# Attention scores from three products of rounded parts of q and k, and chosen-key scores from two fp32 passes

**Trace summary.** The page is one execution under the profiler, slowest core; times in us unless marked ns, Lnnn a source line. Parts: engine busy times, 40 slices in busy tenths (PEclk is TensorE's granted clock), DMA queues, the critical chain, the costliest instruction groups (busy, mean ns, idle before and its releaser), DMA issues. The chain is left out here.

```text
span 4616.5 us, 94772 instructions
## 1 busy us (share of the span) xinstructions
PE 4319.5 (94%) x28214; PEld 3308.5 (72%) x28214; DVE 3325.4 (72%) x7728; ACT 3201.3 (69%) x6955; POOL 1820.3 (39%) x2790
## 2 busy tenths in 40 slices
PE   3579999999999999999999969999999999999997
PEld 3457777777777777777777758887888788778877
DVE  6647777777777777777777757777777877787761
ACT  3457777777777777777777757676766677767752
POOL 1117776777767776777677730000000000000000
PEclk8679999999999999999999989999999999999999
DMA  4460000000000000000000000000000000000006
GB/s 120 121 189 24 20 23 21 24 18 24 21 22 23 20 23 21 24 19 23 22 22 23 20 26 0 0 0 19 0 0 0 19 0 0 0 1 0 0 30 190
DMA packets 205990, 132.93 MB, mean 29 GB/s; under 512 B 22257, under 2 KB 193121, under 8 KB 205921
## 3 DMA queue, kind: packets, MB, share of 16 engines
q1 hardware_dynamic: 196304, 129.79, 9.8%
q10 hardware_dynamic: 9616, 2.31, 0.3%
HBM read 80.41 MB, written 51.64 MB: 29 GB/s over the span
## 5 line engine op out<-in xcount | busy, mean ns | idle before, releaser
L1057 DVE TENSOR_REDUCE at_nmax<-psum 128x2 f32<-128x256 f32 (+1 forms) x1024 | 562.9, 550 | 514.4 <-PE psum L1321 514.4
L1319 PE MATMUL psum<-at_qk 128*128 128x256 f32 (+1 forms) x2048 | 913.0, 527 | 6.6 <-ACT at_prob L1169 0.3
L1178 ACT ACTIVATE at_high<-psum 128x256 f16<-128x256 f32 (+1 forms) x1024 | 513.1, 501 | 369.4 <-PE psum L1336 369.4
L1722 DVE TENSOR_TENSOR mo_h_low<-mo_h,mo_h_high 128x1024 fp32r<-128x1024 f32 x512 | 628.4, 1227 | 191.9 <-ACT mo_h_high L1632 181.9
L1169 ACT ACTIVATE at_prob<-psum,at_nmax 128x128 f32<-128x128 f32 (+1 forms) x2048 | 752.2, 427 | 1.7 <-DVE at_nmax L1057 1.6
L1630 ACT ACTIVATE mo_h<-psum,mo_bias 128x512 f32<-128x512 f32 x1024 | 682.4, 700 | 82.9 <-PE psum L1897 50.6
L1604 POOL TENSOR_TENSOR mo_fresh_mv<-mo_fresh_var,mo_minus_half 128x4 f32<-128x4 f32 x63 | 63.6, 1009 | 1558.1 <-DVE mo_fresh_var L1771 1558.0
L1065 DVE SCALAR_TENSOR_TENSOR at_low<-psum,at_high 128x256 f16<-128x256 f32 (+1 forms) x1024 | 567.5, 554 | 90.9 <-ACT at_high L1178 43.8
L1336 PEld LDWEIGHTS psum<-eye,at_prob 128*128 128x128 f32 x3072 | 367.6, 141 | 229.6 <-issue 126.9
L1336 PE MATMUL psum<-eye,at_prob 128*128 128x128 f32 x3072 | 502.8, 273 | 0.0
L1639 ACT ACTIVATE mo_yT<-psum,mo_b 128x512 f32<-128x512 f32 x256 | 176.8, 690 | 403.7 <-PE psum L1906 400.2
(11 more groups left out here) (241 smaller groups left out, 10131.8 us busy)
## 6 DMA issues: line engine op xcount, KB each, us to landing
d_o<-at_o SPq DMA_DIRECT2D x128, 128.0 KB, 1.9
fi_o<-d_o SPq DMA_DIRECT2D x16, 1024.0 KB, 5.9
d_vs<-se_vals SPq DMA_DIRECT2D x8, 1056.0 KB, 6.1
at_vsel<-d_vs SPq DMA_DIRECT2D x128, 66.0 KB, 1.8
at_qk<-d_kvT SPq DMA_DIRECT2D x64, 128.0 KB, 2.1
d_ks<-se_keysT SPq DMA_DIRECT2D x8, 768.0 KB, 6.4
at_ksel<-d_ks SPq DMA_DIRECT2D x128, 48.0 KB, 1.7
tk_x<-x SPq DMA_DIRECT2D x8, 512.0 KB, 5.4
```

Of the source, the lines that this page charges most:

```text
L1057: nc.vector.tensor_reduce(nmax[:, u, :], S[u % 2][:, 0:2 * unit_keys(u)].rearrange("p (a k) -> p a k", a=2), AX.X, ALU.max, negate=True).t ...
L1178: nc.scalar.activation(high[:, u % 2, 0:n], PT[u % 2][:, 0:n], ACT.Copy, scale=WEIGHT_SCALE).then_inc(high_ready, 1)
L1319: nc.tensor.matmul(out, qk[:, h, t * P:(t + 1) * P], qk[:, base:base + h + 2:h + 1, 0:n], start=True, stop=False)
L1722: nc.vector.tensor_tensor(hs[1][:, e % 2, tiles], h[:, tiles], hs[0][:, e % 2, tiles], ALU.subtract).then_inc(h_low[k], 1)
```

**Timings so far.**

| what | value |
|---|---|
| time, median of 3 runs (lowest to highest) | 4614.74 us (4612.84 to 4618.07) |
| time of the profiled execution | 4618.3 us |
| its span | 4616.5 us |
| busy over the span: TensorE, weight loads, VectorE, ScalarE, GpSimd | 94%, 72%, 72%, 69%, 39% |
| busy from 1900 to 2200 us, inside the attention stage: TensorE, VectorE, ScalarE | 294.97, 222.10, 230.97 us of 300 |
| waits from 700 to 2500 us: transposes of heads (L1304) for ScalarE's copy (L1194) | 34.4 us, 97 times |
| granted TensorE clock from 1900 to 2200 us | 1.00 |

**Task.**

```python
q = jnp.concatenate([q_nope, q_rope], axis=-1)          # 16 heads x 96
k1 = jnp.concatenate([k_nope, jnp.broadcast_to(k_rope, (B, N_HEAD, T, ROPE_D))], axis=-1)
...
a1 = _attn(q, k1, v1, causal=True)
a2 = _attn(q, ks, vs, causal=False)                     # 32 chosen keys
a3 = _attn(q, kw, vw, causal=True)
out = g[:, 0] * a1 + g[:, 1] * a2 + g[:, 2] * a3
...
x = x + attention(xn) + experts(xn)                     # x: 32 x 256 x 128, fp32
```

**Patch.**

`qk` becomes two fp32r tiles, a rounded part (`qk[0]`) and the rest (`qk[1]`). ScalarE copies each transposed head into the rounded part; a new VectorE subtraction, `head_low`, makes the rest from PSUM, and it is this one that now raises `heads_ready`. The latent shared by the heads is no longer loaded into `qk` by a DMA but split by VectorE from `latT`, twice per batch row. A unit's scores are three fp32r products in place of one fp32 product. The scores of the chosen keys are two fp32 passes, one over each part of q. Before the attention stage the semaphores of the earlier stages are cleared and freed, with a barrier of all engines.

```diff
-    qk = sb("at_qk", [P, QUAD + 2 * STEP, T])
+    qk = [sb(f"at_qk_{k}", [P, QUAD + 2 * STEP, T], F32R) for k in ("high", "low")]
...
-                if renew:
-                    sp.wait_ge(s_ps, UNITS * (i + 1))
-                    load_shared(b + 1, g % 2)
...
+            def split_shared(b, s):
+
+                wait(dve, s_ps, UNITS * (QUADS * b - 1 + s) if isinstance(b, int) else UNITS * QUADS * b - UNITS * (1 - s))
+                dve.wait_ge(tok_in, 32 * (b + 1))
+                slot = SHARED + STEP * s
+                nc.vector.tensor_copy(qk[0][:, slot, :], latT[:]).then_inc(shared_high, 1)
+                dve.wait_ge(shared_high, 2 * b + s + 1)
+                nc.vector.tensor_tensor(qk[1][:, slot, :], latT[:], qk[0][:, slot, :],
+                                        ALU.subtract).then_inc(shared_ready[s], 1)
+
+            def head_low(q, s, h):
+
+                dve.wait_ge(heads_high, QUAD * q + h + 1)
+                pair = slice(h, h + SHARED + STEP * s + 2, SHARED + STEP * s + 1)
+                nc.vector.tensor_tensor(qk[1][:, pair, :], HM[h].rearrange("p (a n) -> p a n", a=2), qk[0][:, pair, :],
+                                        ALU.subtract).then_inc(heads_ready, 1)
...
                     if u == 5:
                         chosen_back(i)
+                    if u >= 4 and not last:
+                        head_low(i + 1, 1 - s, u - 4)
+                    if u == 7 and g >= 2 and more(i):
+                        split_shared(b + 1, g % 2)
...
-                step = SHARED + STEP * s + 1
-                nc.scalar.activation(qk[:, h:h + step + 1:step, :], HM[h].rearrange("p (a n) -> p a n", a=2),
-                                     ACT.Copy).then_inc(heads_ready, 1)
+                pair = slice(h, h + SHARED + STEP * s + 2, SHARED + STEP * s + 1)
+                nc.scalar.activation(qk[0][:, pair, :], HM[h].rearrange("p (a n) -> p a n", a=2),
+                                     ACT.Copy).then_inc(heads_high, 1)
...
-                nc.tensor.matmul(out, qk[:, h, t * P:(t + 1) * P], qk[:, base:base + h + 2:h + 1, 0:n], start=True,
-                                 stop=False)
+                for j, k in ((0, 0), (0, 1), (1, 0)):
+                    nc.tensor.matmul(out, qk[j][:, h, t * P:(t + 1) * P], qk[k][:, base:base + h + 2:h + 1, 0:n],
+                                     start=(j == 0 and k == 0), stop=False)
...
-                for h in range(QUAD):
-                    last = nc.tensor.matmul(M[1][h * KEEP:(h + 1) * KEEP, 0:T], ksel[:, h * KEEP:(h + 1) * KEEP],
-                                            qk[0:HD, h, :], start=True, stop=True)
+                for n, part in enumerate(qk):
+                    for h in range(QUAD):
+                        last = nc.tensor.matmul(M[1][h * KEEP:(h + 1) * KEEP, 0:T], ksel[:, h * KEEP:(h + 1) * KEEP],
+                                                part[0:HD, h, :].bitcast(F32), start=(n == 0), stop=(n == 1))
...
+            nc.clear_and_free_semaphores(st.sems)
+            nc.all_engine_barrier()
             attention(nc, a, st, ctx)
```

More of the change, by code:

```diff
@@ L80, in sem @@
     def sem(name):
-        return ctx.enter_context(nc.semaphore(name))
+        st.sems.append(nc.alloc_semaphore(name))
+        return st.sems[-1]
     tmp = ExitStack()
@@ L861, in attention @@
     tok_in = sem("at_tok_in")
-    shared_in = [sem(f"at_shared_in{s}") for s in range(2)]
+    shared_high = sem("at_shared_high")
+    shared_ready = [sem(f"at_shared_ready{s}") for s in range(2)]
     in_split = sem("at_in_split")
@@ L880, in attention @@
     k_roped = sem("at_k_roped")
+    heads_high = sem("at_heads_high")
     heads_ready = sem("at_heads_ready")
@@ L944, in load_inputs @@
                 sp.dma_start(latT[:], st.d_kvT[ds(b, 1)].rearrange("b c n -> c (b n)")).then_inc(tok_in, 16)
-            def load_shared(b, s):
-                sp.dma_start(qk[:, SHARED + STEP * s, :], st.d_kvT[ds(b, 1)].rearrange("b c n -> c (b n)"))\
-                    .then_inc(shared_in[s], 16)
             def load_ksel(q):
@@ L979, in _ @@
             load_inputs(0)
-            load_shared(0, 0)
-            load_shared(0, 1)
             load_ksel(0)
@@ L1153, in _ @@
             split_nq(0)
+            split_shared(0, 0)
+            split_shared(0, 1)
             rest(0, 0)
+            for h in range(QUAD):
+                head_low(0, 0, h)
             unit_max(0, 0, 0)
@@ L1314, in scores @@
                 if u == 0:
-                    pe.wait_ge(shared_in[s], 16 * (i // QUADS + 1))
+                    pe.wait_ge(shared_ready[s], i // QUADS + 1)
                 wait(pe, p_ready, UNITS * i + u - 1)
@@ L1375, in body @@
                         else:
+                            pe.wait_ge(heads_ready, QUAD * (i + 1))
                             pe.wait_ge(q_taken, HALVES * (q + 1))
@@ L2099, in dram @@
             return nc.dram_tensor(f"d_{name}", shape, F32, kind="Internal").ap()
+        st.sems = []
         st.psum = ctx.enter_context(nc.psum_tensor("psum", [P, 8, 512], F32))
```

**Outcome.** New time over old: 1.0485, so slower.

The changed kernel takes 4840.8 us (median of 4 runs, 4834.11 to 4842.11) against 4615.84 us before: a ratio of 1.0485, with a 95% interval of 1.0467 to 1.0503. That is 225 us slower.

A forecast was written before the change was run, and what follows sets the result against it. TensorE was taken to lead the attention stage, busy 295 of 300 us. The third head's 1.7 us delay less about 0.6 given back was put at net 1.0 us per quad, times 128, 128 us slower: 4740 us, between 4590 and 4830.

The forecast's parts named there:

- the main mechanism: Attention units 4 to 7: added VectorE work, 2.7 us per quad plus 0.35 for splits, delays the next head's transposes.
- a delay of 1.7 us per quad from VectorE: Head transposes: the third head's start 1.7 us later because they wait for VectorE's subtraction.
- the faster scores: Scores within a quad: cheaper products give back about 0.6 us of the delay by the quad's end.
- the wait of the head transposes for the new subtraction: Head transposes, which already waited 0.33 us for ScalarE's copy, now also wait for the subtraction, queued behind other VectorE work.
- VectorE's part: Head transposes in a quad: the second head's start 0.75 us later, the third's 1.7 us later.
- the gain of TensorE: Attention stage: TensorE's own work falls by about 0.8 us per quad, 105 us in all.
- the term: Score products: 0.22 us saved in a long unit, 0.1 in a short one, about 1.3 us per quad.
- The price of each product: Scores: an fp32r product of 512 columns follows the one before by 0.24 us, three taking about 0.72 against 0.94.
- The second chosen pass: Chosen-key scores: the added pass costs at most 0.64 us, taken as 0.45 us.
- The rival: Attention stage: units ahead absorb VectorE's lag, the 105 us are kept, about 4510 us; chance of faster 0.2.

**Why the prediction was wrong in size.**

The direction was right and so was the main mechanism; 128 us were forecast and 225 measured. The forecast was a delay of 1.7 us per quad from VectorE, less 0.6 that the faster scores give back (this makes 1.1; the sum was written with 1.0). Measured, the delay is 1.44, nothing comes back in the net, and a fall of TensorE's clock, which the forecast did not have, takes about 0.3. What the change adds on VectorE is the whole of the loss: with the four subtractions per quad left out, and all of TensorE's new work in place, the kernel takes 4617.6 us against 4615.6 before.

**The main cause is the wait of the head transposes for the new subtraction.** Three heads of a quad are transposed one after the other into one PSUM bank. Before, ScalarE's copy freed it; now VectorE must read it too, and it comes to it after the low part of the weights and other work. In the changed kernel TensorE waits 266 us for this in all. With the subtractions kept but reading another bank, and so without this wait, the kernel takes 4675.6 us, with it 4840.8: the gate is worth 165 us, with what it does to the clock. This step of the prediction held.

**The size of VectorE's part.** The prediction had the second head's transposes 0.75 us later and the third's 1.7 later. With the subtractions and the gate alone, added to the old kernel, they start 0.73 and 1.80 us later after the turn of unit 3 (mean of 112 quads), and the kernel took 4800.4 us: 185 us more, or 1.44 per quad. That is near. Of the 225 us, VectorE's work without the gate is 58 us, since the chosen-value products wait for what VectorE does later.

**The step that failed is the gain of TensorE.** The prediction had its work fall by 0.8 us per quad, 105 us in all, of which 0.6 per quad would come back against the delay. Measured, nothing is left of it: with the subtractions left out the kernel takes 2 us more than before, and beside the gate, at full clock, a batch row takes 79.82 us with the new products and the second pass and 79.74 with the old ones. Three things made the difference.

- The three products save less than the term had: 0.15 us in a long unit (0.94 to 0.79) and 0.07 in a short one (0.51 to 0.44), 0.88 us per quad where 1.3 was put. The price of each product was taken from a distance in the middle of a group; the first of a group took 0.32 us, not 0.24.
- The second chosen pass is paid almost in full where it runs. It starts 0.45 us behind the first, 58 us in 128 quads, and with it left out the changed kernel takes 53 us less. At full clock a batch row then takes 78.28 us: beside the gate the three products give back 0.37 us per quad, and the second pass takes 0.39.
- The scores of three units between the turn of unit 3 and the chosen-value products of unit 6 save 0.15 + 0.07 + 0.07 = 0.29 us, and give nothing back: without the subtractions that stretch is 6.69 us in the mean of 112 quads, where it was 6.58. A chain of copies and waits sets it, though TensorE was 98% busy before. Without the subtractions the head transposes in it wait 0.26 us per quad longer for ScalarE's copy and 0.19 longer for the queries that GpSimd rotates. Outside the stretch the expected 0.88 - 0.45 - 0.29 = 0.14 us per quad is there: 11.94 us became 11.82. The two nearly cancel. The loss of 0.1 inside it is likely the split of the latent, which VectorE now does: it lies over a GpSimd operation that took 0.65 us instead of 0.47, and only the two quads of a batch row behind a split start their heads later, by 0.2 us. No run took the split out.

**What was not in the prediction at all is the clock.** Before, the granted clock is 1.00 throughout the stage; after, 0.98. In a stretch behind a wait of 1.22 us and another at the gate it is 0.56, with 0.50 from 972 to 975 us, and a transpose takes 0.42 us instead of 0.27. Batch rows with such a drop are 81.61 us long, the others 79.82; over the 32 rows that is 37 us. The Trainium skill, TensorE: Matmul & The Clock Gate, Part 1, knows two levels of that clock, 1.2 and 2.4 GHz; the trace agrees, with 0.50 in the drop and 1.00 outside it. Neither half of the change brings a drop in the stage by itself: the gate with the old fp32 products has none, and the new products without the gate have none. The length of the waits does not decide it: the gate with the old products waits up to 1.41 us in one quad without a drop, the changed kernel waits 1.22 and 0.81 us in batch rows at full clock too, and with one more bank for the heads a drop came after waits of 0.61 and 0.78 us. What sets a drop off stays open.

**The sum as measured:** the change without the subtractions 2 us, VectorE's work 58, the gate 165, of which about 37 by the clock and 128 by the wait: 225. The split of 58 and 165 is by taking the gate away; in that run the bank that the subtraction reads is written again two units later, and no wait for that shows in its trace.

**The rival**, that the units ahead absorb VectorE's lag and the time falls to 4510 us, fails on both sides: the lag is not absorbed, and the gain it would have kept is not there.

**What to carry to other kernels.**

Before an operation is put between the reader of a PSUM bank and the next writer, look at where it stands in its engine's order: here two subtractions of 0.68 us became 2.1 us of waiting per quad (266 us in 128 quads). An engine that is 98% busy is still not the limit of every stretch: take a saving as time only where no chain of copies sets the distance between two marks. And price a group of matmuls from its first start to the start of what follows, not by the spacing in its middle.

**What the hardware showed that was not expected.**

- TensorE's granted clock falls to 0.50 for stretches of a kernel that keeps the engine 89% busy, and the batch rows hit were 1.8 us longer. Waits of 0.61 and 0.78 us stood ahead of a drop in one run, and waits of 0.85 and 1.41 us with the longer fp32 products brought none.
- Taking a VectorE operand from SBUF instead of PSUM made the subtraction slower in the mean, 750 against 678 ns, through the one of the four in a quad that lay over two GpSimd operations (0.97 to 1.08 us; the others 0.64 to 0.68), and one of these operations took 1428 against 1094 ns.
- Three fp32r products of 512 columns take 0.79 us together against 0.94 for one fp32 product: the gain is a sixth, not what the 0.24 us of one alone would give.
